# Self-attention in a Perceiver block: the weights' transposes ahead of the scores in TensorE's step

**Profiler page.** The page is one execution under the profiler, slowest core; times in us unless marked ns, Lnnn a source line. Parts: engine busy times, 40 slices in busy tenths (PEclk is TensorE's granted clock), DMA queues, the critical chain, the costliest instruction groups (busy, mean ns, idle before and its releaser), DMA issues. The chain is left out here.

```text
span 1148.7 us, 28781 instructions
## 1 busy us (share of the span) xinstructions
PE 1106.4 (96%) x9696; PEld 906.5 (79%) x9696; DVE 826.4 (72%) x1949; ACT 587.8 (51%) x1728; POOL 665.0 (58%) x838
## 2 busy tenths in 40 slices
PE   6989999999999999999988899999999999999998
PEld 5857777777777777777756688878878888799998
DVE  5757767787765777666765888777877879676774
ACT  3425454555454554545554576666666767622221
POOL 0258777877766776776884755555544546512221
PEclk8999999999999999999999999999999999999999
DMA  9313122222222222222332100000000000000000
GB/s 330 135 33 93 56 65 66 65 65 57 58 72 59 56 61 66 61 57 75 126 105 72 77 2 2 1 2 1 1 2 1 2 1 2 1 11 10 18 18 19
DMA packets 26561, 57.68 MB, mean 50 GB/s; under 512 B 3136, under 2 KB 7616, under 8 KB 24768
## 3 DMA queue, kind: packets, MB, share of 16 engines
q1 hardware_dynamic: 26432, 55.96, 15.7%
HBM read 53.86 MB, written 2.10 MB: 49 GB/s over the span
## 5 line engine op out<-in xcount | busy, mean ns | idle before, releaser
L876 PE MATMUL ps<-rounded 128*128 128x256 f32 (+1 forms) x1376 | 414.6, 301 | 5.6 <-issue 2.5
L877 PE MATMUL ps<-rounded 128*128 128x256 f32 (+1 forms) x1376 | 391.5, 284 | 0.0
L878 PE MATMUL ps<-rounded 128*128 128x256 f32 (+1 forms) x1376 | 391.5, 284 | 0.0
L876 PEld LDWEIGHTS ps<-rounded 128*128 128x128 f32 x1376 | 259.9, 189 | 74.1 <-issue 68.1
L878 PEld LDWEIGHTS ps<-rounded 128*128 128x128 f32 x1376 | 260.8, 190 | 1.5
L877 PEld LDWEIGHTS ps<-rounded 128*128 128x128 f32 x1376 | 260.6, 189 | 1.4
L564 POOL TENSOR_TENSOR words<-words 128x256 f32<-128x256 f32 (+1 forms) x128 | 128.8, 1006 | 155.4 <-DVE words L1301 153.6
L718 ACT ACTIVATE words<-ps,words 128x257 f32<-128x257 f32 x256 | 119.5, 472 | 160.9 <-DVE words L1282 160.9
L811 ACT COPY words<-ps 32x256 f32<-32x256 f32 x256 | 93.0, 363 | 58.2 <-PE ps L1085 55.9
L1296 DVE TENSOR_TENSOR words<-ps,words 128x256 f32<-128x256 f32 (+1 forms) x128 | 71.2, 556 | 62.7 <-PE ps L878 59.9
L1282 DVE TENSOR_REDUCE words<-ps 128x2 f32<-128x514 f32 x128 | 87.9, 687 | 30.7 <-PE ps L908 30.7
(11 more groups left out here) (112 smaller groups left out, 2146.5 us busy)
## 6 DMA issues: line engine op xcount, KB each, us to landing
words<-in_kvT SPq DMA_DIRECT2D x64, 257.0 KB, 2.7
words<-in_kvn SPq DMA_DIRECT2D x64, 256.0 KB, 2.6
words<-in_pairs SPq DMA_DIRECT2D x8, 1024.0 KB, 6.5
words<-in_x SPq DMA_DIRECT2D x2, 1024.0 KB, 9.6
words<-in_qS SPq DMA_DIRECT2D x1, 2048.0 KB, 9.1
words<-in_gu SPq DMA_DIRECT2D x2, 1024.0 KB, 8.8
words<-in_oS SPq DMA_DIRECT2D x1, 2048.0 KB, 8.2
out<-words SPq DMA_DIRECT2D x8, 256.0 KB, 2.1
```

The source lines that it names most:

```text
L876: nc.tensor.matmul(o, wh, xh, start=first and j == 0, stop=False)
L877: nc.tensor.matmul(o, wh, xl, start=False, stop=False)
L878: ins = nc.tensor.matmul(o, wl, xh, start=False, stop=last and j == n - 1)
```

**Starting point.**

| | before |
|---|---|
| median of the runs | 1149.24 us |
| the profiled execution's own time | 1150.66 us |
| its span in the profile | 1148.7 us |
| PE busy | 1106.4 us (96%) |
| DVE busy | 826.4 us (72%) |
| ACT busy | 587.8 us (51%) |
| POOL busy | 665.0 us (58%) |
| chain that ended last, share of PE | 40% |

**Task.**

```python
def _L0_attn_ref(hidden_states, q_w, kr_w, down_w, upk_w, upv_w, o_w):
    q = (hidden_states @ q_w.T).reshape(b, s, NH, HD).transpose(0, 2, 1, 3)
    k_r = hidden_states @ kr_w.T
    ...                                  # rotary positions on q and on k_r
    c_kv = hidden_states @ down_w.T
    k_c = c_kv @ upk_w.T
    v = (c_kv @ upv_w.T).reshape(b, s, NKV, HD).transpose(0, 2, 1, 3)
    ...                                  # kf from k_c and k_r; kf and v repeated 4 times
    scores = jnp.einsum('bhqd,bhkd->bhqk', q, kf) / jnp.sqrt(jnp.asarray(HD, dt))
    scores = jnp.where(causal, scores, jnp.finfo(dt).min)
    attn = jax.nn.softmax(scores, axis=-1)
    out = jnp.einsum('bhqk,bhkd->bhqd', attn, v)
    out = out.transpose(0, 2, 1, 3).reshape(b, s, NH * HD)
    return out @ o_w.T
```

**Patch.** In TensorE's step the block with the transposes is moved from behind the block with the scores to ahead of it. Its waits move with it. Nothing else is changed.

```diff
@@ -1064,6 +1064,13 @@
                     last.then_inc(sqk_done, 1)
+                if alive(r, 3, cur, prev):
+
+                    pe.wait_ge(sweights_ready, n - 2)
+                    at_least(pe, bd_act, n - 3)
+                    for e in range(2):
+                        last = nc.tensor.transpose(TRS[:, e * P:(e + 1) * P], sm[:, 1 - g, e * P:(e + 1) * P], ident)
+                    last.then_inc(strans_done, 1)
                 if alive(r, 2, cur, prev):
 
                     wm, a = item(r, 2)
@@ -1077,13 +1084,6 @@
                             last = nc.tensor.matmul(o, qv, kv, start=True, stop=True)
                     last.then_inc(sscore_done, 1)
-                if alive(r, 3, cur, prev):
-
-                    pe.wait_ge(sweights_ready, n - 2)
-                    at_least(pe, bd_act, n - 3)
-                    for e in range(2):
-                        last = nc.tensor.transpose(TRS[:, e * P:(e + 1) * P], sm[:, 1 - g, e * P:(e + 1) * P], ident)
-                    last.then_inc(strans_done, 1)
                 if alive(r, 4, cur, prev):
```

**Forecast.** The prediction took TensorE to bound self-attention (busy 156.88 of 160 us). From 1149 us it took 7 for boundaries saved over 64 steps and added 1 given back, forecasting 1143 us, range 1136 to 1150.

**Outcome.** Change in run time: -0.41%.

| | before | after |
|---|---|---|
| median of 20 runs | 1150.29 us (1147.43 to 1153.32) | 1145.37 us (1143.29 to 1148.52) |
| ratio after to before | | 0.9959, 95% interval 0.9951 to 0.9967 |
| the profiled execution's own time | 1150.66 us | 1144.48 us |
| its span in the profile | 1148.7 us | 1142.6 us |
| PE busy | 1106.4 us | 1091.7 us |

The kernel became faster by 4.9 us, 0.41%. (The median before is now over 20 runs, the first three among them, hence 1150.29.)

A forecast was written before the change was run, and what follows sets the result against it.

The forecast's parts named there:

- the gaps between its groups: TensorE's idle time in self-attention between instruction groups of different shapes: 0.13, 0.07 and 0.17 us in the step at 710 us.
- the saving: Reordering TensorE's groups in self-attention saves 0.07 to 0.20 us a step, by estimate 0.11; 64 steps give 4.5 to 13 us.
- The boundary behind the product: From the product's last load to the next group: 0.13 us idle becomes a 128x128 to 128x128 boundary costing 0.13 to nothing.
- The boundary behind the scores: From scores to the next group: values follow, both load 128x64, so the 0.07 us of idle time should go.
- Transposes to the next group: Behind the transposes: the 0.17 us of idle time moves from ahead of the values to between transposes and scores.
- the early transposes: Transposes come 0.62 us earlier; steps after the short pairs may wait about 0.1 us for their inputs, 1 to 2 in all.
- The slack of 0.2 us: Time left between ACT's four copies ending at 709.93 and the transposes' start expected near 710.14 us.
- the later scores: Scores and softmax come 0.37 us later; nothing is delayed where DVE's own product ahead of the mask is the wide one.
- The way to slower: Transposes in front hold TensorE 0.2 us longer in half the steps, boundaries save nothing: 1155 us; slower by over 0.2%: 0.15.
- its other half: Part of the slower case: later scores delay mask, exponential and reciprocal in each narrow step.

**Why the time fell, and why by 4.9 us.**

The main cause: TensorE bounds self-attention, and in each of its 64 steps it went from four changes between 128-column and 64-column weight loads to two. The product for queries and keys and the transposes of the softmax weights load 128 columns; the scores, and the product of weights and values (the values, for short), load 64. From the start of the product's last load to the start of the next product's first, a step took 2.32 us before and 2.02 after where nothing waits. Three runs carry this. With one of the two transposes put back between scores and values, and the other left in front, the stretch was 2.33 us again and the kernel took 1156.87 us, beside 1151.0 of the kernel before. With both transposes behind the values instead, it was 1.97 us. With the old order, but the transposes made of 64-column loads as scores and values are, it fell to 2.24 us although the transposes then had eight matmuls in place of two.

The Trainium skill, "TensorEngine Tiling (Array Packing)", "Key Properties", states that changing the tiling mode, and not just the tile, drains the engine. The traces agree in direction: from the start of the scores' loads it is 0.62 us to transposes of 128 columns, 0.47 to transposes of 64 and 0.46 to the values, also 64.

Point by point:

- The prediction said that TensorE bounds the stage (156.88 us busy of 160) and that the gaps between its groups are what the change can touch. Right. It let the stage end at 960 us; its steps run until 1002, and the last of them, where the stage empties, had no term in the sum.
- It priced the saving at 0.07 to 0.20 us a step, likeliest 0.11. This is the step that was mis-sized: it was 0.30. The boundary behind the product was to give 0 to 0.13 and gave 0.19 (from start to start 0.32 before, 0.13 after). The boundary behind the scores gave 0.16 (0.62 to 0.46) and not the 0.07 of visible idle time. In both places I took the idle time between the end of one group's loads and the start of the next for the whole cost, but where widths agree the next loads begin before the last ones end. Transposes to the next group cost 0.04 more (0.37 to 0.41), and values to product 0.01.
- It said that the early transposes would wait about 0.1 us in the steps that follow the shortest ones, 1 to 2 us in all. The place was right, the size too small: in step 0 of a tile they waited 0.40 us and in step 2 0.46, both for ScalarE's copies of the transposes before, which took back 0.87 us of the 2.40 that eight steps could gain. The slack of 0.2 us was read against the place where the scores' loads begin, 0.32 behind the product; the transposes can begin 0.13 behind it, and against that the kernel before had 0.02 us to spare in step 0 (709.95 against 709.93) and none in step 2 (720.72 against 720.77). Besides, once each step is 0.3 us shorter, TensorE arrives earlier at work that other engines time.
- It said that the later scores delay nothing where VectorE's wide product stands ahead of the mask. In the changed kernel the mask waited for the scores 17 times between 680 and 950 us, 4.1 us in all, among them for 0.30 us in step 0, where the wide product does stand ahead (before, not once).
- It did not see three more losses: values that met VectorE still reading their bank, 0.30 us a tile; the filling of the stage, whose first eight steps gained nothing, with one wait of 1.06 us for the scaled weights; and its emptying, where the lead over the kernel before, at the same step, fell from 7.72 to 6.19 us.
- Put together from the profiled executions, which lie 6.1 us apart where the medians lie 4.9: 64 steps at 0.30 would be 19 us. The changed kernel was 0.49 us behind before the stage's first transposes, by nothing that it changed, and 0.78 behind after eight steps; the next 52 steps brought 8.5 us, 0.16 a step; the emptying took 1.5.
- So the forecast of 1143 us from 1149 came near 1145.37, and its range held, by luck as much as by insight: a saving almost three times as large as assumed and a far larger amount given back nearly cancelled. The sum did not have the right terms.
- The way to slower that it named needed boundaries that save nothing, and they saved 0.30 us; its other half, scores that delay the mask, did happen. How much of the waits in step 2 comes from later scores and how much from the earlier transposes was not taken apart.

That the waits were avoidable is shown: with the old order kept in steps 0 and 2 of each tile of eight, the kernel took 1142.47 us, ratio to before 0.9928 (0.9910 to 0.9946) against 0.9959 (0.9951 to 0.9967) of the change as it was made.

**What to carry to other kernels.**

Where TensorE bounds a loop, group the matmuls by the width of their weight loads (here 128 and 64 columns, the two that were measured), and read the price of a boundary from start to start of the groups, never from the idle time that the trace prints ahead of one. Then look, step by step, for operands that the group moved forward now reaches too early, and leave the old order in those steps. Read the slack of such an operand against the earliest start that the group will have in its new place. A faster bottleneck also shortens every other engine's slack, so slack read at the old pace is an upper bound. Where a wait is for several semaphores, look up when each of them was signalled: the row may name one that had long been done.

**What the runs showed of the hardware.**

- The scores' 16 loads of 64 columns, into the two halves of the array by turns, take 0.55 us together though each lasts about 0.136: they start 0.03 us apart in the mean, and several are under way at once. The next 64-column group starts 0.46 us behind the first of those 16, a 128-column group 0.61 to 0.62 behind it.
- The boundary from product to transposes, 128 to 128 columns but from rounded to full 32-bit operands, costs 0.13 us from start to start, little more than the spacing within the product (0.12). The change of operand type is not what costs.
- Values to whatever loads 128 columns took 1.01 to 1.02 us, whether the product or the transposes followed, and transposes to product only 0.17. In no run did a 64-column group follow the values, so what that change of width costs stays open.
